# Third layer of a four-layer block: one tile's mixing set between the two expert pairs, and the expert weights turned ahead of the fourth tile

## The chip, the cores and the metric

The kernel runs on one core of a Trainium2 chip. The metric is the device time of one execution in microseconds (us), as the median of several runs; lower is better.

## The reference, cut to what matters

The input is 64 sequences of 32 rows with 512 columns, 2,048 rows in all. Four layers each add something to it, and each layer mixes the rows of a sequence first and then works row by row:

```
x = x + L0_ffn(L0_cond(x, cond))      # three large products with silu
x = x + L1_ffn(L1_cond(x, cond))      # a product and a low-rank one of 2 of 8 experts
x = x + L2_ffn(L2_cond(x, cond))      # this case
x = x + L3_ffn(L3_cond(x, cond))      # a sign product, scaled on both sides

# L2_cond: a 32x32 matrix per sequence mixes its rows, and a bias is added
out = einsum('boi,bih->boh', agg_w, x) + agg_b[:, :, None]

# L2_ffn, flat = the mixed rows
logits = einsum('th,eh->te', flat, router_weight) + router_bias     # 64 experts
scores = softmax(logits)
topk_w, topk_idx = top_k(scores, 8)
w_dense = zeros(T, 64).at[arange(T), topk_idx].add(topk_w)
out = flat * topk_w.sum(-1) + einsum('te,eh->th', w_dense, expert_bias)
```

So a row of the third layer needs its mixed row (`flat`), 64 logits, the eight largest exponentials among them, and a product of these weights with a 64x512 table.

## The kernel before

The rows are cut into 16 tiles of 128 rows (4 sequences each), and the tiles into 4 groups of 4. All of x lies in SBUF. Each engine has its own program, written out by hand, and the engines wait for each other by semaphores. Nothing plans the order of the work: it is the order of the calls in each engine's program.

The third layer works group by group, in these steps. `g` is the group; the steps of group `g+1` and `g+2` stand between those of group `g` on TensorE.

- **Mixing**, `mix_rows(g, places)`, TensorE: for each tile four products of 32x32 by 32x512, one per sequence, into the PSUM bank of the tile. `places` says which of the group's four tiles, in the order that `order2(g)` gives. In the rows these are `ps<-xs,agg`, `ps<-osc,agg` or `ps<-stg,agg`, 32x512 (x is read from a buffer named xs, osc or stg). Each float32 product is two records on TensorE, so one tile is x8.
- **Eviction**, `rows_out(g, places)`, ScalarE: bank to `cS[g]` with a bias (line 1104 before, 1106 after).
- **Turning**, `turn_c(g, places)`, TensorE, line 850: four 128x128 transposes per tile, back into the tile's bank (`ps<-pack_c,cS`).
- **Storing**, `store_c(g)`, VectorE, line 1336: the turned tile to `cT`.
- **Router**, `router2(g)`, TensorE: eight products into bank 4 (`ps<-cT,wr`). ScalarE takes the logits out with their bias (`lgT`, line 1109 before), TensorE turns them (`turn_logits2`, line 864), and VectorE finds the eight largest (`route2`). ScalarE's `exp` stands inside that.
- **Weights**, `turn_weights(g)`, TensorE, line 870: two transposes of the kept exponentials `wcat`; ScalarE copies them out (`wT`, line 1036 before).
- **Experts**, `experts2(g, a)`, TensorE: for a = 0 and 1 a pair of products of 64x128 by 64x512 (`ps<-eb,wT`), one product for each of the group's four tiles, into banks 5, 6, 7 and `g`. A pair is x4 in the rows.
- **Adding**, `final2(g)`, VectorE, line 1372: x plus the experts' part; the mixed rows, scaled on ScalarE (line 1122), are added to x by a DMA that GpSimd issues (`add_scaled`, line 614).

TensorE's order is in `layer2(g)`, called for g = 0, 1, 2; `last2` follows for the fourth group and begins the fourth layer. Between `turn_c` of the first two and the last two tiles stands one product of ones with a bias (`ps<-bias,ones`), whose result nothing uses. ScalarE's order is in its own function of the same name, `layer2(g)`, called for g = 0 to 3. The fetch of x for group g + 2 (`fetch`, SyncE, line 417) goes through DRAM.

At the start of the fourth layer VectorE and GpSimd each subtract two quarters of a group (`split_x`; `c_lo` in the rows), and GpSimd adds a bias to 4 tiles (`bias_3`, line 631) and builds a block matrix (line 527).

Of the kernel before, what the change touches and what calls it, by code (L numbers as in the profile page):

```python
# [28 lines left out]
GT = 4  # L29
G = NT // GT  # L30
# [22 lines left out]
def build(nc, A, out):  # L53
    ctx = ExitStack()
    with ctx:
# [3 lines left out]
        def sem(name):  # L59
            return ctx.enter_context(nc.semaphore(name))  # L60
# [115 lines left out]
        def bank(i):  # L176
            return ps[:, i, :]
# [23 lines left out]
        def xT(g):  # L201

            if g < 2:
                return early_x[:, g * GT * D:(g + 1) * GT * D].rearrange("p (b n) -> p b n", b=TB)
            return xs[:] if g == 2 else osc[:]
# [52 lines left out]
        s_cT = [sem(f"s_cT{i}") for i in range(4)]  # L258
# [35 lines left out]
        s_xT = [sem(f"s_xT{g}") for g in range(G)]  # L294
# [40 lines left out]
        def order2(g):  # L335

            return tuple((max(g - 1, 0) + n) % GT for n in range(GT))

        def base2(g):

            return GT if g == 0 else 0

        def experts_bank(g, j):

            return bank((5, 6, 7, g)[j])
# [312 lines left out]
        def _(pe):  # L658
            def mm(o, l, r, start=True, stop=True):
                return pe.matmul(o, l, r, start=start, stop=stop)  # L660

            def cols(j):
                return slice(j * P, (j + 1) * P)
# [167 lines left out]
            def mix_rows(g, places):  # L831

                for n in places:
                    j = order2(g)[n]
                    at = slice(j * ROWS, (j + 1) * ROWS)
                    if g == 1:
                        pe.wait_ge(s_x_new[1], GT * (G - 1) + j + 1)
                    if g >= 2 and n == GT - 1:
                        pe.wait_ge(s_x_new[2], GT * (g - 1))
                    for b in range(TB):  # L840
                        ins = mm(bank(base2(g) + j)[b * ROWS:(b + 1) * ROWS], agg[at, 1, g * GT + b], xT(g)[at, b])
                    ins.then_inc(s_cond_mm[2], 1)

            def turn_c(g, places=range(GT)):

                for n in places:
                    j = order2(g)[n]
                    pe.wait_ge(s_cS, GT * g + n + 1)
                    for s in range(S):
                        ins = pe.transpose(bank(base2(g) + j)[:, cols(s)], cS[g][:, j, cols(s)], ident)  # L850
                    ins.then_inc(s_c_turned, 1)

            def router2(g):
                pe.wait_ge(s_cT[2], GT * (g + 1))
                for s in range(S):
                    c = cT2(g)[:, s].rearrange("p (a h n) -> p h a n", a=2, h=2)
                    for h in range(2):
                        ins = mm(bank(4)[h * E2:(h + 1) * E2, 0:2 * P], wr2[:, s, 0:E2], c[:, h], s == 0, s == S - 1)
                ins.then_inc(s_router2, 1)

            def turn_logits2(g):
                pe.wait_ge(s_lgT2, g + 1)
                for a in range(2):
                    ins = pe.transpose(bank(4)[:, (2 + a) * P:(3 + a) * P], lgT2[:, cols(a)], ident)  # L864
                ins.then_inc(s_logits2, 1)

            def turn_weights(g):
                pe.wait_ge(s_wcat, g + 1)
                for a in range(2):
                    ins = pe.transpose(bank(4)[:, cols(a)], wcat[:, 2 * a:2 * a + 2].rearrange("p j e -> p (j e)"), ident)  # L870
                ins.then_inc(s_wcat_turned, 1)

            def experts2(g, a):
                pe.wait_ge(s_wT2, g + 1)
                for h in range(2):
                    e = slice(h * E2, (h + 1) * E2)
                    mm(experts_bank(g, 2 * a + h), wT2[e, cols(a)], eb2[e]).then_inc(s_product[2], 1)
# [24 lines left out]

            def layer2(g):
                if g:
                    turn_c(g + 1, (0, 1))
                    pe.wait_ge(s_x_new[2], GT * g)
                    mm(bank(7), ones[:], bias3[:])
                    turn_c(g + 1, (2, 3))
                    turn_weights(g)
                    experts2(g, 0)  # L910
                pe.wait_ge(s_cT[2], GT * (g + 1) + 1)
                experts2(g, 1)
                router2(g + 1)
                if g + 2 < G:
                    pe.wait_ge(s_xT[g + 2], 16 * GT)
                    mix_rows(g + 2, (0, 1, 2))
                turn_logits2(g + 1)
                if g + 2 < G:
                    mix_rows(g + 2, (3,))
# [71 lines left out]
            for g in range(G - 1):  # L991
                layer2(g)
# [41 lines left out]
        def _(act):  # L1034
            def copy(o, i):
                return act.activation(o, i, ACT.Copy)  # L1036
# [48 lines left out]
            def exp(s_ready, s_done, g, width):  # L1085
                act.wait_ge(s_ready, g + 1)
                act.activation(ex[:, :, 0:width], lg[:, :, 0:width], ACT.Exp).then_inc(s_done, 1)
# [12 lines left out]
            def rows_out(g, places):  # L1100
                for n in places:
                    j = order2(g)[n]
                    act.wait_ge(s_cond_mm[2], GT * g + n + 1)
                    act.activation(cS[g][:, j], bank(base2(g) + j), ACT.Identity,
                                   bias=biasN[:, g * GT + j:g * GT + j + 1]).then_inc(s_cS, 1)

            def layer2(g):
                act.wait_ge(s_router2, g + 1)
                act.activation(lgT2[:], bank(4)[:, 0:2 * P], ACT.Identity, bias=rbT).then_inc(s_lgT2, 1)
                if 0 < g < G - 1:  # L1110
                    rows_out(g + 1, (0, 1))
                exp(s_shifted2, s_exp2, g, E2)
                if 0 < g < G - 1:
                    rows_out(g + 1, (2, 3))
                act.wait_ge(s_wcat_turned, g + 1)
                copy(wT2[:], bank(4)[:, 0:2 * P]).then_inc(s_wT2, 1)
                if g == 0:
                    rows_out(1, range(GT))
                act.wait_ge(s_share, g + 1)
                act.wait_ge(s_c_turned, GT * (g + 1))  # L1120
                for j in range(GT):
                    act.activation(cS[g][:, j], cS[g][:, j], ACT.Copy, scale=stat[:, 3, j:j + 1]).then_inc(s_cS_scaled, 1)

            act.wait_ge(s_biasN, 1)
            rows_out(0, range(GT))
            for g in range(G):
                layer2(g)
# [421 lines left out]
```

## Time and profile before

| what | us |
|---|---|
| median of 3 runs (lowest, highest) | 555.39 (554.42, 556.16) |
| the profiled execution, its own time | 554.72 |
| its span, from the first instruction to the last | 552.6 |
| TensorE busy in the span | 533.2 (96%) |
| third layer with its run-in, on TensorE | about 444 to 477 |

The busy share of an engine counts every instruction as long as its record; records of TensorE overlap. How long a step holds TensorE is therefore read from one step's start to the next step's start in the timeline.

### The profile page before, as it was taken

Reading aid. Unit: us, or ns where it says so; the run is one execution under the profiler, and the core shown is the slowest. Engines: PE = TensorE matmul, PEld = TensorE weight load, DVE = VectorE, ACT = ScalarE, POOL = GpSimd, SP = SyncE. Lnnn points to the kernel's source line nnn. Section 1 sums busy time; section 2 is a strip of 40 time slices with the busy share of each in tenths; the row PEclk is TensorE's granted clock in tenths of the full one; section 3 lists DMA queues with packets and bytes.
Section 4 is the critical chain, followed back from the end, with each engine's and each line's share of the span. In section 5 each row is a group of like instructions: output and inputs, shape, how many; then the busy total and the mean of one; then the engine's idle time right before and its main releaser. Section 6 shows DMA issues by size and latency. Waiting matters only on the chain.

```text
span 552.6 us, 6980 instructions
## 1 busy us (share of the span) xinstructions
PE 533.2 (96%) x2647; PEld 394.3 (71%) x2647; DVE 251.8 (46%) x537; ACT 140.8 (25%) x247; POOL 171.7 (31%) x165
## 2 busy tenths in 40 slices
PE   7999999999999999999999999999999999949996
PEld 6788888888888888888888886453536545627784
DVE  3532333722123522225423326271725278896775
ACT  4322222322223222223222221000001256432332
POOL 3699991400000300001103900130002000194986
PEclk9999999999999999999999999999999999988999
DMA  8498330295000320000305004989989449551213
GB/s 306 148 421 309 93 99 0 70 144 108 0 0 0 94 76 0 0 0 1 95 1 135 1 0 63 166 121 250 126 197 229 95 145 181 96 95 59 77 58 115
DMA packets 80534, 57.67 MB, mean 104 GB/s; under 512 B 61696, under 2 KB 66816, under 8 KB 79744
## 3 DMA queue, kind: packets, MB, share of 16 engines
q1 hardware_dynamic: 77840, 42.09, 34.4%
q0 software_dynamic: 2592, 15.21, 9.3%
q8 instruction: 14, 0.23, 0.2%
q10 hardware_dynamic: 80, 0.08, 0.0%
q14 instruction: 8, 0.07, 0.0%
HBM read 35.04 MB, written 12.81 MB: 87 GB/s over the span
## 4 chain that ended last, share of the span: by engine, by line
PE 93%; DVE 5%; ACT 1%; DMA 1%; issue 0%; POOL 0%; DVEq 0%; POOLq 0%
PE ps L660 91%; DVE c_lo L1162 2%; PE ps L850 1%; DVE cT L1162 1%; DVE xs L1162 1%; DMA pack_a<-in_pack_a 1%; DVE t L1162 0%; DVE cT L1336 0%; PE ps L811 0%; DVE c_lo_odd L1162 0%; PE ps L864 0%; PE ps L967 0%; ACT c_hi_odd L1036 0%; ACT wT L1036 0%; POOL silu L557 0%
## 5 line engine op out<-in xcount | busy, mean ns | idle before, releaser
L660 PE MATMUL ps<-c_lo,wl 128*128 128x512 f32 x448 | 172.9, 390 | 0.3 <-POOL c_lo L515 0.3
L660 PE MATMUL ps<-c_hi,wl 128*128 128x512 f32 x448 | 173.0, 390 | 0.1
L1162 DVE TENSOR_TENSOR hff<-silu,ps 128x512 f32<-128x512 f32 x56 | 38.5, 688 | 162.1 <-PE ps L660 162.1
L660 PEld LDWEIGHTS ps<-c_lo,wl 128*128 128x128 f32 x448 | 84.1, 188 | 18.6 <-POOL c_lo L515 0.7
L660 PEld LDWEIGHTS ps<-c_hi,wl 128*128 128x128 f32 x448 | 84.0, 188 | 18.0 <-ACT c_hi L1036 0.8
L660 PE MATMUL ps<-wl,h_hi 128*128 128x512 f32 x224 | 87.7, 391 | 0.0
L660 PE MATMUL ps<-wl,h_lo 128*128 128x512 f32 x224 | 87.2, 389 | 0.0
L1162 DVE TENSOR_TENSOR h_lo<-hff,h_hi 128x512 fp32r<-128x512 f32 x56 | 47.2, 843 | 39.1 <-ACT h_hi L1036 39.1
L1036 ACT ACTIVATE h_hi<-hff 128x512 fp32r<-128x512 f32 x56 | 35.4, 632 | 112.5 <-DVE hff L1162 112.5
L1070 ACT ACTIVATE silu<-ps 128x512 f32<-128x512 f32 x56 | 33.5, 598 | 116.3 <-PE ps L660 116.3
L515 POOL TENSOR_TENSOR c_lo<-cT,c_hi 128x512 fp32r<-128x512 f32 x8 | 10.7, 1343 | 156.9 <-ACT c_hi L1036 156.9
L660 PE MATMUL ps<-wbase,cT 128*128 128x512 f32 x128 | 56.5, 594 | 0.0
L660 PEld LDWEIGHTS ps<-wl,h_hi 128*128 128x128 f32 x224 | 42.1, 188 | 10.4 <-issue 1.7
L660 PEld LDWEIGHTS ps<-wl,h_lo 128*128 128x128 f32 x224 | 42.1, 188 | 8.6
L660 PEld LDWEIGHTS ps<-wbase,cT 128*128 128x128 f32 x128 | 23.7, 190 | 28.0 <-issue 28.0
L586 POOL TENSOR_TENSOR x_all<-x_all,bbase 128x512 f32<-128x512 f32 x16 | 21.8, 1399 | 30.8 <-DMA wlb<-in_wlb 30.7
L577 POOL COPY prod<-x_all 128x512 f32<-128x512 f32 x16 | 10.1, 645 | 55.0 <-DVE x_all L1162 37.7
L1217 DVE STREAM_TRANSPOSE tr<-ps 128x512 f32<-128x512 f32 x16 | 11.2, 709 | 34.3 <-PE ps L660 34.3
L508 POOL TENSOR_TENSOR prod<-prod 128x512 f32<-128x512 f32 (+1 forms) x22 | 24.7, 1124 | 1.7
L638 POOL TENSOR_TENSOR x_all<-x_all,t 128x512 f32<-128x512 f32 x15 | 20.6, 1381 | 8.4 <-DVE t L1162 8.4
L505 POOL TENSOR_TENSOR prod<-att_bc,pack_c 128x1024 f32<-128x1024 f32 x11 | 22.3, 2024 | 0.8
L1162 DVE TENSOR_TENSOR c_lo<-cT,c_hi 128x512 fp32r<-128x512 f32 x12 | 21.5, 1822 | 0.1
(181 smaller groups left out, 601.9 us busy)
## 6 DMA issues: line engine op xcount, KB each, us to landing
wl<-in_wl POOLq DMA_DIRECT2D x14, 768.0 KB, 9.3
stg<-y_dram SPq DMA_DIRECT2D x64, 128.0 KB, 5.1
xs<-in_x SPq DMA_DIRECT2D x4, 1024.0 KB, 8.0
x_all<-in_x SPq DMA_DIRECT2D x1, 4096.0 KB, 14.8
y_dram<-prod SPq DMA_DIRECT2D x16, 256.0 KB, 2.2
x_dram<-x_all SPq DMA_DIRECT2D x4, 1024.0 KB, 6.9
x_all<-cS POOLq DMA_DIRECT2D x4, 1024.0 KB, 7.1
out_x<-x_all SPq DMA_DIRECT2D x15, 256.0 KB, 2.0
```

The costliest lines, as they stand in the source:

```text
L505: step(pool.tensor_tensor(prod[:], a.unsqueeze(3).broadcast_to([P, GT, K, ROWS]), wk[:, i].unsqueeze(1).broadcast_to([P, GT, K, ROWS]), AL ...
L508: step(pool.tensor_tensor(prod[:, :, 0:n], prod[:, :, 0:n], prod[:, :, n:2 * n], ALU.add))
L515: pool.tensor_tensor(c_lo[:, s], cT[:, s], c_hi[:, s].bitcast(F32), ALU.subtract).then_inc(s_c_lo_even, 1)
L577: pool.tensor_copy(halves_x[:, j % 2], x_all[:, j, :].rearrange("p (s c h) -> p h s c", s=S, h=2)).then_inc(s_parted, 1)
L586: pool.tensor_tensor(x_all[:, j, :], x_all[:, j, :], bbase[:], ALU.add).then_inc(s_base_bias, 1)
L638: pool.tensor_tensor(xg, xg, t1[:, j], ALU.add).then_inc(s_x_new[3], 1)
L660: return pe.matmul(o, l, r, start=start, stop=stop)
L850: ins = pe.transpose(bank(base2(g) + j)[:, cols(s)], cS[g][:, j, cols(s)], ident)
L1036: return act.activation(o, i, ACT.Copy)
L1070: act.activation(silu[:, m % 2], bank(4 + 2 * (m % 2)), ACT.Silu).then_inc(s_silu, 1)
L1162: return dve.tensor_tensor(o, a, b, op)
L1217: dve.transpose(tr[:, q % 2], bank(4 + q)).then_inc(s_turned1, 1)
```

## The change

On TensorE, the mixing of the first tile (in `order2`'s order) of group g + 2 moves from behind the router to a place ahead of the second expert pair, for g = 0 and 1; the other two tiles of that batch stay where they were. The wait ahead of it asks for two stored tiles in place of one. Three tiles are turned ahead of the ones-product in place of two, and the weights are turned ahead of the fourth tile, for g = 1 and 2. On ScalarE the eviction of the first tile moves to the end of the previous group's work, and the other evictions close up. No instruction is added or left out.

```diff
             def layer2(g):                       # TensorE
                 if g:
-                    turn_c(g + 1, (0, 1))
+                    turn_c(g + 1, (0, 1, 2))
                     pe.wait_ge(s_x_new[2], GT * g)
                     mm(bank(7), ones[:], bias3[:])
-                    turn_c(g + 1, (2, 3))
                     turn_weights(g)
+                    turn_c(g + 1, (3,))
                     experts2(g, 0)
-                pe.wait_ge(s_cT[2], GT * (g + 1) + 1)
+                pe.wait_ge(s_cT[2], GT * (g + 1) + 2)
+                if g + 2 < G:
+                    pe.wait_ge(s_xT[g + 2], 16 * GT)
+                    mix_rows(g + 2, (0,))
                 experts2(g, 1)
                 router2(g + 1)
                 if g + 2 < G:
-                    pe.wait_ge(s_xT[g + 2], 16 * GT)
-                    mix_rows(g + 2, (0, 1, 2))
+                    mix_rows(g + 2, (1, 2))
                 turn_logits2(g + 1)
                 if g + 2 < G:
                     mix_rows(g + 2, (3,))
...
             def layer2(g):                       # ScalarE
...
                 if 0 < g < G - 1:
-                    rows_out(g + 1, (0, 1))
+                    rows_out(g + 1, (1, 2))
                 exp(s_shifted2, s_exp2, g, E2)
                 if 0 < g < G - 1:
-                    rows_out(g + 1, (2, 3))
+                    rows_out(g + 1, (3,))
...
                 for j in range(GT):
                     act.activation(cS[g][:, j], cS[g][:, j], ACT.Copy, scale=stat[:, 3, j:j + 1]).then_inc(s_cS_scaled, 1)
+                if g + 2 < G:
+                    rows_out(g + 2, (0,))
```

TensorE in `layer2(0)`, as a difference (a product counts once here). `xs,agg` is mixing, `eb,wT` an expert pair, `cT,wr` the router:

```order
 L850 MATMUL ps<-pack_c,cS 128x128 x16
+L660 MATMUL ps<-xs,agg 32x512 x4
 L660 MATMUL ps<-eb,wT 128x512 x2
 L660 MATMUL ps<-cT,wr 64x256 x8
-L660 MATMUL ps<-xs,agg 32x512 x12
+L660 MATMUL ps<-xs,agg 32x512 x8
 L864 MATMUL ps<-pack_c,lgT 128x128 x2
```

One batch of twelve mixing products has become one of four ahead of the second expert pair and one of eight behind the router.

TensorE in `layer2(1)`, as a difference; ahead of the first row stand the turned tiles, x8 before and x12 now:

```order
 L660 MATMUL ps<-bias,ones 128x512
-L850 MATMUL ps<-pack_c,cS 128x128 x8
 L870 MATMUL ps<-pack_c,wcat 128x128 x2
-L660 MATMUL ps<-eb,wT 128x512 x4
+L850 MATMUL ps<-pack_c,cS 128x128 x4
+L660 MATMUL ps<-eb,wT 128x512 x2
+L660 MATMUL ps<-osc,agg 32x512 x4
+L660 MATMUL ps<-eb,wT 128x512 x2
 L660 MATMUL ps<-cT,wr 64x256 x8
-L660 MATMUL ps<-osc,agg 32x512 x12
+L660 MATMUL ps<-osc,agg 32x512 x8
```

The weights (line 870) are now followed by one tile's turning, not by the experts, and the expert pairs stand apart with a mixing batch between them.

ScalarE in its `layer2(1)` before, with what each instruction waits for:

```order
L1109 ACTIVATE lgT<-ps,small 128x256 [waits s_router2]
L1104 ACTIVATE cS<-ps,biasN 128x512 [waits s_cond_mm2] x2
L1087 ACTIVATE ex<-lg 128x256 [waits s_shifted2]
L1104 ACTIVATE cS<-ps,biasN 128x512 [waits s_cond_mm2] x2
L1036 ACTIVATE wT<-ps 128x256 [waits s_wcat_turned]
```

and now, from the eviction that has moved into the end of `layer2(0)`:

```order
L1106 ACTIVATE cS<-ps,biasN 128x512 [waits s_cond_mm2]
L1111 ACTIVATE lgT<-ps,small 128x256 [waits s_router2]
L1106 ACTIVATE cS<-ps,biasN 128x512 [waits s_cond_mm2] x2
L1089 ACTIVATE ex<-lg 128x256 [waits s_shifted2]
L1106 ACTIVATE cS<-ps,biasN 128x512 [waits s_cond_mm2]
L1038 ACTIVATE wT<-ps 128x256 [waits s_wcat_turned]
```

Two evictions still stand between the logits and the exponentials; one, not two, stands behind them.

## Rows read from the trace of the kernel before

**Rows 1.** The page's fourth part: the chain's shares by engine.
```profile
PE 93%; DVE 5%; ACT 1%; DMA 1%; issue 0%; POOL 0%; DVEq 0%; POOLq 0%
```

**Rows 2.** Chain that ended last, in order of time: start us, us, what.
```profile
448.85 2.50 DVE cT L1336 x4
...
458.75 0.39 ACT wT L1036
...
489.24 8.93 DVE c_lo L1162
```

**Rows 3.** Timeline of PE: start us, us, line, op, out<-in, count [idle before].
```profile
444.90 1.24 PE L660 MATMUL ps<-stg,agg 32*32 32x512 f32 x16
446.08 1.13 PE L660 MATMUL ps<-eb,wT 64*128 64x512 f32 x4
447.14 1.09 PE L660 MATMUL ps<-stg,agg 32*32 32x512 f32 x16
448.16 2.09 PE L850 MATMUL ps<-pack_c,cS 128*128 128x128 f32 x16
450.17 1.13 PE L660 MATMUL ps<-eb,wT 64*128 64x512 f32 x4
451.39 1.95 PE L660 MATMUL ps<-cT,wr 128*64 128x256 f32 x16
453.26 1.11 PE L660 MATMUL ps<-xs,agg 32*32 32x512 f32 x24
454.31 0.44 PE L864 MATMUL ps<-pack_c,lgT 128*128 128x128 f32 x2
454.68 1.06 PE L660 MATMUL ps<-xs,agg 32*32 32x512 f32 x8
455.67 1.09 PE L850 MATMUL ps<-pack_c,cS 128*128 128x128 f32 x8
456.60 1.02 PE L660 MATMUL ps<-bias,ones 128*128 128x512 f32 x2
457.46 1.04 PE L850 MATMUL ps<-pack_c,cS 128*128 128x128 f32 x8
458.33 0.38 PE L870 MATMUL ps<-pack_c,wcat 128*128 128x128 f32 x2
459.19 1.99 PE L660 MATMUL ps<-eb,wT 64*128 64x512 f32 x8 [0.47 <-ACT wT L1036]
461.11 1.95 PE L660 MATMUL ps<-cT,wr 128*64 128x256 f32 x16
...
470.83 1.95 PE L660 MATMUL ps<-cT,wr 128*64 128x256 f32 x16
```

**Rows 4.** Timeline of ScalarE, VectorE and SyncE in the same stretch.
```profile
450.99 1.74 SPq L417 DMA_DIRECT2D osc<-x_dram  x4
...
453.38 0.47 ACT L1109 ACTIVATE lgT<-ps,small 128x256 f32<-128x256 f32 x1 [1.41 <-PE ps L660]
...
457.29 0.08 DVE L1359 DVE_READ_ACCUMULATOR wcat<-rest,ex 128x1 f32 x1
...
458.04 2.48 DVE L1336 COPY cT<-ps 128x512 f32<-128x512 f32 x4
...
467.75 2.48 DVE L1336 COPY cT<-ps 128x512 f32<-128x512 f32 x4
```

**Rows 5.** Tile osc, 445 to 475 us: its DMAs from issue to landing.
```profile
DMA to landing us min/median/max: 3.1/4.3/5.5
```

**Rows 6.** Timeline of GpSimd (POOL) at the start of the fourth layer.
```profile
488.99 2.78 POOL L626 TENSOR_TENSOR c_lo<-cT,c_hi 128x512 fp32r<-128x512 f32 x2
...
491.47 5.15 POOL L631 TENSOR_TENSOR x_all<-x_all,bias 128x512 f32<-128x512 f32 x4
496.34 1.27 POOL L527 TENSOR_TENSOR prod<-agg,pack_c 128x512 f32<-128x512 f32 x1
```

**Rows 7.** Windows: us, busy us (count) per engine, PEclk, DMA share, GB/s.
```profile
494.39:501.21 6.82, 2.99 (x31) 2.14 (x35) 5.07 (x3) 0.00 (x0) 3.69 (x4) 0.50 0.00 0
```

## Prediction, made before the changed kernel ran

> **What bounds the kernel now.** I read the chain that ended last first, by engine: 93% of it is TensorE [rows 1]. So what TensorE's order costs in a stretch is mostly paid in full; the question is whether that holds in this stretch. The chain in order of time, at the third layer, is TensorE with short insertions. Two matter: VectorE's store of the turned tiles before the router of group 1, and ScalarE's copy of the weights, `wT`, before the experts [rows 2]. The timeline of TensorE gives the price of each step, from its start to the next step's start [rows 3]. The reader should see there that steps follow each other without a gap except for 0.47 us ahead of the experts at 459.19, where `wT` ends the wait, and 0.3 us or so ahead of the router at 451.39, where the store ends it (448.85 + 2.50 = 451.35 [rows 2]). The run-in to group 3 (router at 470.83) repeats the one to group 2 (router at 461.11), 9.72 us later, with the same wait for `wT`.
>
> **Three prices.** They come from starts [rows 3].
>
> - A mixing batch costs the same whatever it holds: three tiles take 454.31 - 453.26 = 1.05 us, two take 448.16 - 447.14 = 1.02, one takes 455.67 - 454.68 = 0.99. The tiles of one batch run side by side; the batch pays for one pass of each of its two halves, and for the end of it.
> - An expert pair between two mixing batches takes 447.14 - 446.08 = 1.06 us. Two pairs in a row with the router behind take 461.11 - 459.19 = 1.92.
> - Turning two tiles takes 456.60 - 455.67 = 0.93 us, so one more is 0.44; from the weights' transposes to the experts it is 459.19 - 458.33 = 0.86, two transposes and ScalarE's 0.39 [rows 2] with the hand-overs.
>
> **The change, part by part.**
>
> *Mixing ahead of the second pair, group 0.* Before, the pair starts at 450.17 and the router at 451.39, held by VectorE's store. Now a batch of one tile (0.99) and a pair behind a batch (1.06) end at 450.17 + 2.05 = 452.22. The store no longer holds the router; TensorE does, 0.83 later. The wait for a second stored tile costs nothing: two of the four copies of 2.50 us are done at 450.1 [rows 2].
>
> *The same, group 1.* Before, two pairs take 1.92. Now pair, batch and pair take 1.06 + 0.99 + 1.06 = 3.11, so +1.19. The batch reads x from osc: the last of its four DMAs starts before 450.99 + 1.74 = 452.73 [rows 4] and lands at most 5.5 later [rows 5], 458.2, two us before it is wanted (about 461). No wait there.
>
> *The batch behind the router*, now of two tiles: 1.02 for 1.05, twice, -0.06. It must still cover ScalarE's exit of the logits, 453.38 to 453.85 [rows 4]; the turning of the logits comes at 454.31 [rows 3], so 0.4 us of slack stays unused. Taking a tile out of this batch buys nothing.
>
> *Weights ahead of the fourth tile, groups 1 and 2.* Three tiles, the ones-product and the weights: from 455.67 the weights come at 0.93 + 0.44 + 0.86 = 2.23, 457.90, for 458.33 before. VectorE's last part of `wcat` ends at 457.37 [rows 4], so they don't wait. The experts follow 0.86 later in either order; the fourth tile's 0.44 fits beside ScalarE's copy. That takes 0.43 from each of two groups, nearly all of the 0.47 wait. Would the store hold the router then? For group 3 it ends at 467.75 + 2.48 = 470.23 [rows 4], and TensorE is ready at 470.83 - 0.43 = 470.40: the gain stands whole, with 0.17 to spare. In group 1 TensorE is later anyway.
>
> *ScalarE's evictions.* The one that moves lies between the scaling and the next exit of logits, where ScalarE waits 1.41 us [rows 4]; an eviction is a 128x512 op like the scaling, some 0.6. Two stand ahead of the exponentials as before, so these are not later. Cost nothing; if that slack went, the logits' exit would be late by at most that one eviction.
>
> *No other queue moves.* SyncE's and GpSimd's lists are the same; their instructions shift with what they wait for.
>
> **Sum.** +0.83 + 1.19 - 0.06 - 2 x 0.43 = **+1.10 us**. Nothing behind takes it back: the router of group 3 leads through VectorE's eight largest and additions to GpSimd's last `add_scaled`, and from there GpSimd runs without a break until 497.6 [rows 6]; VectorE's `c_lo`, which needs an instant 0.7, is held for 8.93 us until that ends, and TensorE with it [rows 2, 6]. All of that hangs on the same late point and moves along. The profiled execution's 554.72 becomes 555.82. That execution stands 0.67 under the median of the three runs, 555.39; on the median the forecast is **556.5 us**. A change of 0.3%, 1.7 us, is about what a measurement can tell from none; this lies under it.
>
> *Bounds of the unknown.* A batch wedged between two pairs isn't in the trace. Its upper neighbour is the batch of two tiles behind transposes, 446.08 - 444.90 = 1.18 [rows 3]; taken for both wedged batches it adds 0.38. Its lower end is nothing, if the batch ran beside the pairs. I take 0.99, as the pair at 446.08 stands between two batches and takes its full 1.06: no overlap where the trace shows the same neighbours.
>
> The Trainium skill (TensorEngine Tiling (Array Packing), Key Properties) says that tiles of the array work independently and can run products in parallel; a batch on rows 32 to 63 could then run beside an expert product on rows 64 to 127. That would give the first rival. The trace speaks against it at the pair just named, and the same section says that a change of tiling mode drains the engine, which leaves no room for it.
>
> **Rivals.**
>
> 1. *The wedged batch is nearly free*, and fills idle array rows. For it: the batch uses one quarter of the rows. Against it: the 1.06 at 446.08 and one price for one to three tiles [rows 3]. Then group 0 stays at its store (0), and -0.86 and -0.06 remain: 553.8 on the profile, 554.5 on the median.
> 2. *Slower, by the clock.* In the 7 us in which `c_lo` holds TensorE its granted clock falls to 0.50, the lower level, 1.2 GHz, from 494.39 to 501.21, and only 2.99 us of work lie in that stretch [rows 7]; at 2.4 GHz they would have taken half, so it costs 1.5. Shifted by 1.1 us, work and stretch can stand otherwise to each other. Were all 6.82 us filled with work, the cost would be 3.4, or 1.9 more: 558.4 on the median. It decides the sign against 0.3% once more than 1.1 us of additional work falls into the stretch (0.57 lost beside the 1.10). The runs before span 1.74 us, which such a stretch would explain; so part of this lies in the median already.
> 3. *The hold on `c_lo` breaks.* If VectorE's subtraction met a gap in GpSimd's run, up to 8.93 - 0.7 = 8.2 us would go: about 548. For it: the price is large and turns on some 0.2 us (GpSimd's `c_lo` starts at 488.99, VectorE's at 489.24 [rows 2, 6]). Against it: both start from the same event, which the change shifts for both, and GpSimd has no gap. The Trainium skill (SBUF — State Buffer, Who interferes with whom) has a VectorE instruction with two SBUF inputs wait for one GpSimd instruction that reads SBUF; by that the hold would end after one of the some 1.2 us steps, and 6 to 7 us would go. The trace shows 8.93 across seven instructions of GpSimd, so it doesn't bear that out.
>
> **How the numbers follow.** The sum as it stands 0.70, the nearly free batch 0.08, the clock 0.18, the broken hold 0.04. The sum's own range, with its upper bound and the scatter of runs, is 555.4 to 557.3. The range given, 554.7 to 558.0, takes in most of the clock's case and the upper part of the first rival's. Slower by over 0.3% (above 557.1): most of the clock's case and a tenth of the sum's, 0.25. Faster by over 0.3% (under 553.7): the broken hold and a little of the first rival, 0.05. The rest, 0.70, is within it.
>
> **What would show it.** Right: in TensorE's timeline a batch x8 with about 1 us of its own between the pairs in groups 0 and 1; the batch behind the router, x16, still near 1.02; the idle 0.47 ahead of the experts down to about 0.05 in groups 1 and 2; routers of groups 1, 2 and 3 later by 0.83, 1.6 and 1.1. Wrong: pairs whose starts stand 1 us apart in spite of the batch (first rival); a wait of the third tile's turning for ScalarE, or of the second pair for osc, which would be costs that I put at nothing; `c_lo` under 8 us (third rival).

## The result, and the profile after

| | before | after |
|---|---|---|
| median, 13 runs each | 555.17 us | 557.01 us |
| lowest to highest | 554.42 to 556.16 | 555.83 to 558.13 |
| ratio after to before, 95% interval | | 1.003 (1.0021 to 1.0039) |
| profiled execution, own time / span | 554.72 / 552.6 | 557.31 / 555.2 |

By the ratio the change costs 1.7 us (1.2 to 2.2). The forecast was +1.10 us and 556.5 us, in a range of 554.7 to 558.0.

The timeline of TensorE after the change (start us, us, line, op, out<-in, count, idle before; `...` stands for rows left out, here and below), to be read beside [rows 3]:

```profile
446.41 1.13 PE L660 MATMUL ps<-eb,wT 64*128 64x512 f32 x4
...
450.52 1.06 PE L660 MATMUL ps<-xs,agg 32*32 32x512 f32 x8
451.51 1.13 PE L660 MATMUL ps<-eb,wT 64*128 64x512 f32 x4
452.57 1.95 PE L660 MATMUL ps<-cT,wr 128*64 128x256 f32 x16
454.45 1.09 PE L660 MATMUL ps<-xs,agg 32*32 32x512 f32 x16
455.47 0.44 PE L864 MATMUL ps<-pack_c,lgT 128*128 128x128 f32 x2
...
459.06 0.38 PE L870 MATMUL ps<-pack_c,wcat 128*128 128x128 f32 x2
459.27 0.60 PE L850 MATMUL ps<-pack_c,cS 128*128 128x128 f32 x4
459.91 1.13 PE L660 MATMUL ps<-eb,wT 64*128 64x512 f32 x4
460.97 1.06 PE L660 MATMUL ps<-osc,agg 32*32 32x512 f32 x8
461.96 1.13 PE L660 MATMUL ps<-eb,wT 64*128 64x512 f32 x4
463.02 1.95 PE L660 MATMUL ps<-cT,wr 128*64 128x256 f32 x16
...
472.27 1.95 PE L660 MATMUL ps<-cT,wr 128*64 128x256 f32 x16
...
499.67 1.65 PE L660 MATMUL ps<-sgn,c_lo 128*128 128x512 f32 x3 [7.12 <-DVE c_lo L1166]
```

This execution reached the third layer 0.33 us later than the one before (the pair at 446.08 then, at 446.41 now); that is taken off below. The wedged batch of one tile holds TensorE from 450.52 to 451.51, 0.99 us, and again from 460.97 to 461.96. The pairs around it take 1.06 each. The idle 0.47 ahead of the experts is gone at 459.91. The routers of groups 1, 2 and 3 come later by 0.85, 1.58 and 1.11 us.

Behind the third layer two things remain. TensorE resumes after `c_lo` 1.12 us later (499.67 for 498.22, less the 0.33). Then the same 39 products take longer. The piece of the chain in order of time, before:

```profile
498.22 4.45 PE ps L660 x39
```

and after:

```profile
499.67 5.52 PE ps L660 x39
```

That is 1.07 us more for the same work. The window of the lower clock after the change, to be read beside [rows 7] (us, busy us and count of PE, PEld, DVE, ACT, POOL, then PEclk, DMA share, GB/s):

```profile
494.98:505.22 10.24, 5.55 (x41) 3.80 (x42) 5.93 (x3) 0.28 (x1) 5.35 (x5) 0.50 0.07 26
```

The granted clock is 0.50 for 10.24 us in place of 6.82, with 5.55 us of work in the stretch in place of 2.99. Half of the difference is 1.28 us. So in these two profiled executions the span's 2.6 us is 0.33 from the start, 1.1 from the order and about 1.1 from the clock. Their mean clocks, the granted clock over the whole execution with 1.000 for the upper level, are 0.994 before and 0.991 after.

### The profile page after: what moved, and what is told of

Same layout as the page of the kernel before. It is cut to its first block, busy times and chain, and to the rows that moved or that the text cites. A ratio compares the mean times of both kernels' runs of the same rounds, so it can differ in the third digit from the quotient of the medians.

```text
span 555.2 us, 6980 instructions
## 1 busy us (share of the span) xinstructions
PE 536.7 (97%) x2647; PEld 395.4 (71%) x2647; DVE 253.9 (46%) x537; ACT 140.8 (25%) x247; POOL 171.4 (31%) x165
## 4 chain that ended last, share of the span: by engine, by line
PE 93%; DVE 5%; DMA 1%; ACT 0%; issue 0%; POOL 0%; DVEq 0%; POOLq 0%
PE ps L660 91%; DVE c_lo L1166 2%; PE ps L850 1%; DVE cT L1166 1%; DVE xs L1166 1%; DMA pack_a<-in_pack_a 1%; DVE t L1166 0%; PE ps L811 0%; DVE c_lo_odd L1166 0%; PE ps L864 0%; PE ps L969 0%; ACT c_hi_odd L1038 0%; POOL silu L557 0%; PE ps L870 0%; DVE x_all L1166 0%
## 5 line engine op out<-in xcount | busy, mean ns | idle before, releaser
L1166 DVE TENSOR_TENSOR h_lo<-hff,h_hi 128x512 fp32r<-128x512 f32 x56 | 49.2, 879 | 39.1 <-ACT h_hi L1038 39.1
```

The costliest lines, as they stand in the source:

```text
L1166: return dve.tensor_tensor(o, a, b, op)
```

## The experiments

Ratios are to runs of the kernel before on the same chip. A theory of two parts was to be tested: the order costs the sum, +1.10 us (two wedged batches cost about 2.0, early weights give 0.87 back); the rest of the measured 1.7 is the lower clock. The rivals: the wedged batch is nearly free; the clock has no part; `c_lo` is slow by itself.

### e1: the early weights alone

```diff
                     mm(bank(7), ones[:], bias3[:])
-                    turn_c(g + 1, (2, 3))
+                    turn_c(g + 1, (2,))
                     turn_weights(g)
+                    turn_c(g + 1, (3,))
                     experts2(g, 0)
```

> The kernel before with one edit: in layer2 of TensorE the weights are turned ahead of the fourth tile; the mixing batches and ScalarE stay as before. The sum of the prediction gives -0.43 us for each of groups 1 and 2, -0.87 us in all; routers of groups 2 and 3 start 0.43 and 0.87 us earlier (group 3: unless the store of the turned tiles holds it). If the early weights bring nothing (ScalarE or the largest-eight chain set the time), 0.

Measured: 554.75 us, ratio 0.9979 (0.997 to 0.9988), -1.2 us (-1.7 to -0.7). Its timeline of TensorE:

```profile
451.59 1.95 PE L660 MATMUL ps<-cT,wr 128*64 128x256 f32 x16
...
458.95 1.99 PE L660 MATMUL ps<-eb,wT 64*128 64x512 f32 x8
460.87 1.95 PE L660 MATMUL ps<-cT,wr 128*64 128x256 f32 x16
...
470.15 1.95 PE L660 MATMUL ps<-cT,wr 128*64 128x256 f32 x16
```

From router to router it is 9.28 us twice, where it was 9.72: -0.44 for each group. The early weights work, and they need neither the wedged batch nor ScalarE's new order.

### e2: the mixing alone

```diff
-                    turn_c(g + 1, (0, 1, 2))
+                    turn_c(g + 1, (0, 1))
                     pe.wait_ge(s_x_new[2], GT * g)
                     mm(bank(7), ones[:], bias3[:])
+                    turn_c(g + 1, (2, 3))
                     turn_weights(g)
-                    turn_c(g + 1, (3,))
                     experts2(g, 0)
```

(against the changed kernel)

> The changed kernel with the weights put back behind all four tiles; only the one-tile mixing between the expert pairs is left, with the evictions to match. A batch that costs the same whatever it holds: +0.83 in group 0, +1.19 in group 1, -0.06 for the two smaller batches, +1.96 us in all. A batch that runs beside the pairs: between -0.06 and 0. The clock's stretch can add to either up to 1.9 us.

Measured: 557.96 us, ratio 1.0034 (1.0021 to 1.0047), +1.9 us. Its timeline:

```profile
451.01 1.06 PE L660 MATMUL ps<-xs,agg 32*32 32x512 f32 x8
452.00 1.13 PE L660 MATMUL ps<-eb,wT 64*128 64x512 f32 x4
453.06 1.95 PE L660 MATMUL ps<-cT,wr 128*64 128x256 f32 x16
...
460.83 1.13 PE L660 MATMUL ps<-eb,wT 64*128 64x512 f32 x4 [0.47 <-ACT wT L1038]
461.89 1.06 PE L660 MATMUL ps<-osc,agg 32*32 32x512 f32 x8
462.88 1.13 PE L660 MATMUL ps<-eb,wT 64*128 64x512 f32 x4
463.94 1.95 PE L660 MATMUL ps<-cT,wr 128*64 128x256 f32 x16
```

From the first batch to the router behind it, 2.05 us; from router to router 10.88, 1.16 over the 9.72 of before. The wait of 0.47 is back. The first rival, the nearly free batch, has fallen.

### e3 and e4: both kernels with TensorE kept at work

```diff
                 for part, s in passes:
+                    if g == 0 and j == 0 and part is lo and s == 0:
+                        pe.wait_ge(s_scaled, S)
+                        for n in range(7):
+                            mm(bank(7), ones[:], bias3[:])
```

> The kernel before with seven 128x512 products into an unused bank, put ahead of the first low part of the sign product, where TensorE waits 7.1 us for c_lo. They leave a wait of about 1 us. If the half-speed stretch comes from that wait, it goes, and 1.5 us or more with it (the profiled execution had 2.99 us of work in the stretch, half of which is its cost). If the fillers delay the low parts, slower.

> The changed kernel with the same seven products. If the change costs 1.10 us by its order and the rest of the measured 1.7 us by the half-speed stretch, this is 1.1 us over e3, and some 2 us under the changed kernel. If the clock has no part in it, it is 1.7 us over e3.

Measured: e3 553.66 us, ratio 0.9961 (0.9948 to 0.9974); e4 554.72 us, 0.9983 (0.9974 to 0.9992). The wait in e3:

```profile
498.45 1.10 PE L660 MATMUL ps<-sgn,c_lo 128*128 128x512 f32 x3 [1.20 <-DVE c_lo L1166]
```

the span and mean clock of e3 and of e4:

```profile
core 0: 551.6 us, clock 1.000
```

```profile
core 0: 552.6 us, clock 1.000
```

and the piece of the chain behind `c_lo`, in e3 and then in e4:

```profile
498.45 3.24 PE ps L660 x39
```

```profile
499.54 3.24 PE ps L660 x39
```

Both executions reach the third layer within 0.03 us of each other (the pair at 446.29 in e3, at 446.26 in e4). With that taken off, TensorE resumes 1.12 us later in e4, as the change did without the seven products. The 39 products take 3.24 us in both; of the 4.45 us before and the 5.52 after the change, 1.21 and 2.28 are thus the lower clock's. For the profiled executions both parts of the theory are shown.

By medians e4 stands 1.06 us over e3, by the quotient of the ratios (1.0022) 1.2 us. Their intervals leave up to some 0.9 us either way, so the medians alone would not tell 1.1 from 1.7. Seven products that compute nothing make the kernel before 2.2 us faster (0.9961) and the changed one 2.6 (from 1.003 to 0.9983). The 0.4 between these is only another form of the difference between 1.7 and 1.2, not a second measurement of it. All 13 runs of the changed kernel have a mean clock of 0.991; for the median over runs the clock's part in the difference is likely, not shown.

The two halves of the change don't add up in the medians either: e1's -1.2 and e2's +1.9 give +0.7, where the sum says 1.1 and the whole change measured 1.7. The intervals of e1 and e2, each half a microsecond or more to either side, allow both. In their profiled executions the 39 products take 4.78 us in e1 and 5.31 in e2, so the lower clock takes 1.5 us of one and 2.1 of the other: it takes a different share of each kernel.

### e5: the hold on `c_lo`

```diff
             split_x(0)
+            pool.wait_ge(s_scaled_lo_odd, 2)
             bias_3(1)
```

> The kernel before with one wait more: GpSimd begins bias_3(1) only when VectorE has done its two subtractions (c_lo). If VectorE's c_lo is held by GpSimd's unbroken run (third rival's mechanism), it now ends with GpSimd's own two subtractions, near 492.4 for 498.2 us, and the kernel is 4 to 7 us faster (5.8 from the hold, up to 1.5 from the clock, some of it given back if GpSimd's later work becomes late). If c_lo is slow by itself, 0 or slower.

Measured: 549.89 us, ratio 0.9892 (0.9872 to 0.9911), -6.0 us. Its timeline of GpSimd, VectorE and TensorE:

```profile
489.55 2.79 POOL L626 TENSOR_TENSOR c_lo<-cT,c_hi 128x512 fp32r<-128x512 f32 x2
489.79 3.71 DVE L1163 TENSOR_TENSOR c_lo<-cT,c_hi 128x512 fp32r<-128x512 f32 x2
...
492.95 1.65 PE L661 MATMUL ps<-sgn,c_lo 128*128 128x512 f32 x3 [1.28 <-DVE c_lo L1163]
493.58 4.96 POOL L631 TENSOR_TENSOR x_all<-x_all,bias 128x512 f32<-128x512 f32 x4 [1.24 <-DVE c_lo L1163]
```

VectorE's two subtractions take 3.71 us, where the first alone took 8.93 [rows 2], and TensorE waits 1.28, where it was 7.1. So the third rival's mechanism is real. It was priced at up to 8.2 us, with the whole hold gone; here GpSimd's own two subtractions still hold VectorE, and TensorE's wait falls by 5.8, as expected of e5. The change itself opens no gap in GpSimd's run, and `c_lo` took 8.96 us after it.

The Trainium skill (SBUF — State Buffer, Who interferes with whom) has a VectorE instruction with two SBUF inputs contend with a GpSimd instruction that reads SBUF. Taken for one instruction at a time, the wait would end with the one that is running. Here it lasted through the whole unbroken run: seven instructions before, two in e5. The measurement decides.

### e6, e7 and e8: what is worth keeping

e6 is e1 with the wait of e5; e7 is e1 with the products of e3; e8 is e6 with one such product in place of seven.

> Weights ahead of the fourth tile (as in e1) and the wait of e5 together, no wedged mixing batch. The two lie in different stretches, so they add: 0.9 us under e5, and under both the kernel before and the changed one.

> Weights ahead of the fourth tile (as in e1) with the seven products of e3. If the clock's stretch blurs the comparisons, this stands 0.87 us under e3 (553.66 where before is 555.86, so ratio to before about 0.9945).

> e6 with one of the seven products of e3, in the 1.3 us that TensorE still waits for c_lo. If that wait is what takes the clock down there (in e6 it is at half from 490.4 to 497.3, with some 6 us of work in it), 2 to 3 us under e6. If the short waits ahead of it (0.8 and 0.6 us) take it down, as e6.

| | us | ratio to before (95%) | mean clock |
|---|---|---|---|
| e6 | 549.27 | 0.9884 (0.9869 to 0.9899) | 0.994 |
| e7 | 552.20 | 0.9947 (0.9933 to 0.996) | 1.000 |
| e8 | 547.46 | 0.9848 (0.9835 to 0.9862) | 1.000 |

e7 met its number: with the clock fixed the early weights give 1.5 us by medians, 0.8 by the quotient of ratios. e6 stands 0.6 under e5 by medians, 0.4 by ratios; the sign is as expected, the size isn't resolved (0.9 was expected). e8's timeline at the product and at the wait:

```profile
489.84 1.02 PE L661 MATMUL ps<-bias,ones 128*128 128x512 f32 x2
...
491.60 1.10 PE L661 MATMUL ps<-sgn,c_lo 128*128 128x512 f32 x3 [0.51 <-DVE c_lo L1168]
```

One product shortens the wait to 0.51 us and the clock stays up; e8 is 1.8 us under e6 by medians, 2.0 by ratios, at the lower end of the 2 to 3 expected. It is 8.3 us (1.5%) under the kernel before and beats both kernels.

### e9: the changed kernel with the wait of e5

> The changed kernel with the wait of e5. The order's cost stays where the rest is faster: 1.1 us over e5, 2.0 us over e6, give or take the clock.

Measured: 549.47 us, ratio 0.9893 (0.9877 to 0.991): level with e5, not 1.1 over it, and 0.2 us over e6 by medians (0.5 by ratios), not 2.0. The expectation missed. In the profiled execution the order still costs what it did; the routers in e9:

```profile
451.40 1.95 PE L661 MATMUL ps<-cT,wr 128*64 128x256 f32 x16
...
461.84 1.95 PE L661 MATMUL ps<-cT,wr 128*64 128x256 f32 x16
...
471.10 1.95 PE L661 MATMUL ps<-cT,wr 128*64 128x256 f32 x16
```

10.44 and 9.26 us, as after the change (10.45 and 9.25). But the lower clock holds less work in it. The window in e5, then in e9:

```profile
492.13:498.96 6.83, 6.01 (x42) 4.19 (x43) 2.26 (x5) 0.40 (x2) 5.59 (x6) 0.50 0.00 0
```

```profile
492.46:495.87 3.41, 3.19 (x35) 2.21 (x35) 1.45 (x3) 0.00 (x0) 2.57 (x3) 0.50 0.00 0
```

Half of 6.01 - 3.19 is 1.4 us, which e9's profiled execution is spared, more than the order's 1.1. The expectation had allowed for the clock, but not for so much of it. That this levels the medians too is likely, not shown: e5 has four runs, at mean clocks of 0.994 (550.98 and 550.88 us), 0.997 (548.91) and 1.000 (548.48), and e9's four all have 0.997. The one run of e5 at the clock of e9 lies 0.6 us under e9's median, which is the expected way.

## Why the prediction was right

- **Price of a batch.** Right: 0.99 us for the wedged batch, both times, and 1.02 for the batch of two. What the order costs is that one batch has become two, in two groups; the early weights give part of it back.
- **Group 0**, +0.83: 0.85. **Group 1**, +0.73 with both edits: 1.58 - 0.85 = 0.73. **Group 2**, -0.46: 1.11 - 1.58 = -0.47. The sum, +1.10, stands at 1.12 where TensorE resumes after `c_lo`.
- **What was put at nothing** cost nothing: no wait for ScalarE's evictions, for osc or for the second stored tile.
- **Nothing takes it back.** Right: the hold of `c_lo` moved along as a whole (TensorE's wait is 7.12 us).
- **The third rival's reasoning.** It stayed out, as forecast, but not because both subtractions start from the same event: each starts behind its own engine's work, VectorE's where its last `cT` instruction ends (486.76 + 2.47 = 489.23 us). The 0.25 us between them before was 0.24 after the change. The other reason, that GpSimd has no gap, held.
- **Mis-sized:** the second rival, the clock, got 0.18 as a case of its own. In the profiled execution it came true in addition to the sum: the lower clock took 1.1 us more. The 1.5 us that it worked out from busy time for the stretch before is 1.21 by the 39 products. Its upper end of 1.9 took the stretch's 6.82 us as fixed; after the change it was 10.24, so 1.9 was no bound. The profiled execution before, at a mean clock of 0.994, was also one of the better ones: of the 23 runs of that kernel that stood beside e1 to e4, 19 had 0.991, as had the profiled executions of e1 and e2, whose stretch at 0.50 is 10.24 us long too. So the 1.1 us between the two profiles is not what the median lost. Nor does the length of the stretch alone explain the spread of the runs before: those 19 still lie between 554.99 and 557.00.
- **Luck in the number.** The sum was put on a median of three runs, 555.39; on the 13-run median, 555.17, it would have given 556.3. Against that the measured 557.01 is 0.7 too high, and the interval of the cost, 1.2 to 2.2 us, begins above the 1.10. It still lies in the sum's own range, 555.4 to 557.3, through the room left there for a dearer batch and for scatter. The batch was not dearer; what filled that room is likely the clock.

## What to carry to other kernels

In this kernel a batch of small products took 0.99 to 1.05 us for one to three tiles. Where that is so, count batches, not products: moving one tile's products out of a batch buys a whole new batch. The wait for ScalarE's copy was better filled with work that was already in line (here the fourth tile's turning), which cost nothing. Before pricing an order by fractions of a microsecond, look for the stretch where the clock is down: keeping TensorE at work there was worth twice the order's 1.1 us (e3, e4), and letting VectorE's short subtraction go ahead of GpSimd's long run five times (e5).

## What the runs showed of the hardware that was not expected

The clock fell to its lower level (a granted clock of 0.50) in e5 and e6 too, where TensorE waits only 1.28 us at `c_lo`, behind waits of 0.78 and some 0.6 us; with those two waits unchanged, one product of 0.86 us in that wait (e8) kept it at 1.000 (0.999 in one run of five). A VectorE subtraction of two SBUF operands took 8.93 us behind seven GpSimd instructions in a row, and 3.12 us in e5, where only two stood ahead of the gap.
